# A GNN kernel's first gather loop: GpSimd's gather of source rows waits for VectorE's statistics of group t-2 in place of group t-4

## The chip, the core and the metric

The kernel runs on one core of a Trainium2 chip. The metric is device time in microseconds (us) of one execution, as the median of several; lower is better. The engines are called as the profile calls them: PE (TensorE), DVE (VectorE), ACT (ScalarE), POOL (GpSimd) and SP (SyncE, which here issues the plain DMAs). POOL issues the indirect DMAs, which gather one table row for each index.

## What is computed

Four graph layers run over the same graph of 50000 nodes with 128 features and 25000 edges that are sorted by destination. Each is wrapped in a layer norm with ReLU and a residual:

```python
h = relu(layernorm(x)); x = x + L0(h, edges)               # GCN, PReLU
h = relu(layernorm(x)); x = x + L1(h, edges, edge_weight)  # weighted sum, then a linear layer
h = relu(layernorm(x)); x = x + L2(h, edges)               # GAT with 4 heads, batch norm
h = relu(layernorm(x)); x = x + L3(h, edges)               # edge MLP, node MLP

def L0(x, edges, W, b, a):                  # the layer that the change touches
    src, dst = edges plus one self loop for each node
    norm = rsqrt(deg)[src] * rsqrt(deg)[dst]
    agg = segment_sum((x @ W)[src] * norm[:, None], dst) + b
    return where(agg >= 0, agg, a * agg)
```

## The kernel before

The program is a row of phases (prep, hist, first, second, project, softmax, attend, x3, mlp). The change is in `phase_first`, which computes L0. The edges stand in 200 tiles of 125 edges, each with one more row for the carry from the tile before; four tiles make a group, and so there are NGE = 50 groups, t = 0 to 49. Each engine runs its own loop over the groups and the engines meet at semaphores alone. One turn of such a loop (a body) also handles two dense blocks of node rows, so that all 50000 rows pass through in the same 50 bodies.

For a group t the work on its edges goes through the engines like this:

- POOL, L840 to L859, gathers the source rows into `Xs[t % 4]` (profile name a_xs) and then the destination nodes' own rows into `Xd[t % 4]` (a_xd), each as four indirect DMAs (`gather_rows`, whose instructions all carry line L533). For t below NR = 16 the source rows take eight DMAs: four from a small table of degrees and slots (t_R) and four from the input. From t = 16 on, four are enough, since SP has by then joined both into one table (t_XR). Every fourth group has no own-row gather on POOL; SP loads those rows.
- DVE, `body` at L958, does in this order: the index copies for group t+3 (L868, L869), the statistics of the dense rows (L883), the statistics of the gathered rows (L889), `dd` (L893, which adds one to `e_dd`), a part of the PReLU of group t-2 (L965), the means and variances (L898 to L908), a dense sum (L956), the scales (L915 to L923), the new rows of group t-2 (L975 `first_xo`, which adds one to `e_x1`), another dense sum, the selection matrices (L932) and the dense PReLU.
- ACT turns the rows of group t-1 into messages (L1036 `first_m` and `first_hd`, the semaphores e_m and e_hd) and copies the carry row from tile to tile (L993).
- PE multiplies and transposes, in a list written out without a loop.
- SP, L791 to L836, loads the dense rows of body t+1 (L799), stores finished rows (L819, L822), and in the first 13 bodies also builds the joined table: copies of 1000 KB (L827) and two narrow copies of 8-byte pieces a body (L830).

What makes POOL wait ahead of a gather is `gate`, a wait with an increment behind it. The order of the gates is the order of POOL's program: for group t first the indices (`e_idx`), then the gate on `e_dd`, then the gate on `e_m` for group t-4, then the source gathers, then the gate on `e_x1` for group t-4, then the own-row gathers. `e_dd` counts the groups whose `dd` is made, so that a wait for t-3 is met by group t-4 and a wait for t-1 by group t-2.

Of the kernel before, what the change touches and what calls it, by code (L numbers as in the profile page):

```python
# [60 lines left out]
def known(g):  # L61
    return isinstance(g, int)


def before(g, n):

    return known(g) and g < n


def there(g, n):  # L70

    return not known(g) or 0 <= g < n


def steps(eng, groups, depth, ahead, body, unroll=4):


    head = unroll * (-(-(depth - 1 + unroll) // unroll))
    main = head + unroll * ((groups - 1 - ahead - head) // unroll)
    for t in range(head):  # L80
        body(t, t % unroll)
    with eng.Fori(head // unroll, main // unroll) as i:
        for u in range(unroll):
            body(i * unroll + u, u)
    for t in range(main, groups + depth):
        body(t, t % unroll)
# [15 lines left out]
def gate(kp, eng, sem, value):  # L102


    eng.wait_ge(sem, value)
    eng.sem_inc(kp.s_gate, 1)


class Mem:
# [13 lines left out]
    def sem(self, name):  # L123
        s = self.marks.enter_context(self.nc.semaphore(f"{self.tag}_{name}"))
        self.sems.append(s)
        return s
# [403 lines left out]
def gather_rows(pool, dst, table, idx, s_rows, lo=0, hi=D):  # L530

    for q in range(GT):
        pool.indirect_dma_start(dst[:, q, lo:hi], None, table,  # L533
                                bass.IndirectOffsetOnAxis(ap=idx[:, q:q + 1], axis=0)).then_inc(s_rows, 16)
# [171 lines left out]
def phase_first(nc, m, kp, T, a):  # L706
# [49 lines left out]
    e_dd, e_sc, e_bi = sem("e_dd"), sem("e_scale"), sem("e_bias")  # L756
# [81 lines left out]
    @block.gpsimd  # L838
    def _(pool):
        def body(t, u):  # L840
            if not there(t, NGE):
                return
            gate(kp, pool, e_idx, t + 1)
            if not before(t, 4):
                gate(kp, pool, e_dd, t - 3)
            if not before(t, 4):
                gate(kp, pool, e_m, (t - 3) * GT)
            if before(t, NR):
                gather_rows(pool, Xs[u], T["R"], irs[u], s_rows[u], D, XR)
                if t >= 4:  # L850
                    gather_rows(pool, Xs[u], a["x"], irs[u], s_rows[u])
            else:
                gather_rows(pool, Xs[u], T["XR"], irs[u], s_rows[u], 0, XR)
            if u and not before(t, 4):
                gate(kp, pool, e_x1, t - 3)
                gather_rows(pool, Xd[u], a["x"], ird[u], s_rows[u])
            if known(t) and t == NR - 1:
                gate(kp, pool, kp.s_copied, 16 * PIECES)
                gate(kp, pool, kp.s_joined, 16 * PIECES)  # L859

        steps(pool, NGE, 10, 0, body)
# [1874 lines left out]
```

## Time and profile before

| what | value |
|---|---|
| time, median of 3 runs | 2582.53 us (2582.09 to 2582.92) |
| profiled execution, first to last instruction (span) | 3055.3 us |
| share of the span: PE, DVE, ACT, POOL busy | 67%, 67%, 57%, 43% |
| mean granted TensorE clock | 0.854 of full speed |
| stretch of `phase_first` in the span | about 200 to 970 us |

The profiled execution is known by its span alone; no time beside the span is given for it. The span is 472.8 us longer than the median of the runs without a profiler. A busy share is a mean over phases with different limits, and the rest of the text reads the stretch of `phase_first` by itself. In the profile's words, an instruction's idle time ends by a releaser: "issue" when nothing that the profile shows was waited for, "remote" when the semaphore's update is on record more than 1.5 us after the instruction that made it had ended.

### The profile page before, as it was taken

Reading aid. Unit: us, or ns where it says so; the run is one execution under the profiler, and the core shown is the slowest. Engines: PE = TensorE matmul, PEld = TensorE weight load, DVE = VectorE, ACT = ScalarE, POOL = GpSimd, SP = SyncE. Lnnn points to the kernel's source line nnn. Section 1 sums busy time; section 2 is a strip of 40 time slices with the busy share of each in tenths; the row PEclk is TensorE's granted clock in tenths of the full one; section 3 lists DMA queues with packets and bytes.
Section 4 is the critical chain, followed back from the end, with each engine's and each line's share of the span. In section 5 each row is a group of like instructions: output and inputs, shape, how many; then the busy total and the mean of one; then the engine's idle time right before and its main releaser. Section 6 shows DMA issues by size and latency. Waiting matters only on the chain. (4 is left out here: it accounts for less than half of the span.)

```text
span 3055.3 us, 48177 instructions
## 1 busy us (share of the span) xinstructions
PE 2047.6 (67%) x9715; PEld 1370.1 (45%) x9715; DVE 2049.9 (67%) x8012; ACT 1734.5 (57%) x4230; POOL 1305.4 (43%) x1309
## 2 busy tenths in 40 slices
PE   2235557667774455555767759966664888898997
PEld 0014445445443445545666734433332445454554
DVE  4375557777766778866656578868886665675664
ACT  1256558777775456656667724479996333333332
POOL 6525554554553655535554300000001566575574
PEclk9577779998888678777777879989998899999998
DMA  7938985544543556654444334459997533343341
GB/s 133 181 60 133 165 163 152 155 142 147 148 142 116 144 173 187 180 171 124 136 138 132 116 102 129 129 187 306 308 306 249 117 81 85 89 99 86 91 103 38
DMA packets 376243, 446.16 MB, mean 146 GB/s; under 512 B 103667, under 2 KB 225338, under 8 KB 376082
## 3 DMA queue, kind: packets, MB, share of 16 engines
q1 hardware_dynamic: 309970, 368.09, 44.1%
q0 software_dynamic: 59840, 74.08, 10.2%
q10 hardware_dynamic: 6272, 2.06, 0.4%
q8 instruction: 76, 1.25, 0.2%
q14 instruction: 85, 0.70, 0.1%
HBM read 288.86 MB, written 185.03 MB: 155 GB/s over the span
## 5 line engine op out<-in xcount | busy, mean ns | idle before, releaser
L533 POOL DMA_INDIRECT second_xs<-t_XX,second_irs x200 | 207.7, 1038 | 178.0 <-issue 70.1
L2437 POOL DMA_INDIRECT mlp_xs<-t_X,mlp_irs x200 | 203.3, 1017 | 173.3 <-issue 109.5
L2444 POOL DMA_INDIRECT out_dram<-mlp_ou,mlp_iro x200 | 216.6, 1083 | 103.6 <-issue 102.7
L2426 POOL DMA_INDIRECT mlp_bx<-t_X,k_bslot x2 | 2.0, 1016 | 597.9 <-POOLq L2710 597.6
L533 POOL DMA_INDIRECT o_xs<-t_XX,project_irs x184 | 184.0, 1000 | 168.0 <-ACT project_he L1643 99.2
L533 POOL DMA_INDIRECT a_xd<-in_x_dram,a_ird x152 | 153.0, 1007 | 232.1 <-DVE first_xo L975 195.1
L2485 DVE TENSOR_TENSOR_SCAN mlp_ms<-mlp_fm,mlp_ms,mlp_mm 128x500 f32<-128x500 f32 x98 | 121.8, 1256 | 140.9 <-ACT mlp_mm L2561 97.8
L2608 PE MATMUL mlp_ps_e<-mlp_h,mlp_we 128*128 128x504 f32 x400 | 193.0, 628 | 22.8 <-ACT mlp_h L2588 11.6
L2621 PE MATMUL mlp_ps_m<-mlp_e,mlp_wn 128*128 128x504 f32 x400 | 194.4, 610 | 0.0
L2305 PE MATMUL x_ps_o<-x_ht,x_wd 128*128 128x512 f32 (+1 forms) x198 | 117.3, 676 | 100.7 <-DVE x_ht L2202 84.1
L1119 PE MATMUL first_ps_carry<-first_m,k_S 126*126 126x128 f32 x400 | 98.2, 332 | 123.6 <-ACT first_m L993 88.5
L2561 ACT ACTIVATE mlp_mm<-mlp_ps_m,mlp_bn 128x500 f32<-128x500 f32 x100 | 66.4, 678 | 192.3 <-PE mlp_ps_m L2621 94.1
L1119 PEld LDWEIGHTS first_ps_carry<-first_m,k_S 126*126 126x126 f32 x400 | 75.0, 220 | 213.3 <-issue 213.2
L533 POOL DMA_INDIRECT a_xs<-t_XR,a_irs x136 | 137.8, 1013 | 74.5 <-issue 38.7
L1022 ACT ACTIVATE first_h<-first_x,first_nb,first_rs 128x128 f32<-128x128 f32 x391 | 159.9, 481 | 0.7 <-DVE first_nb L921 0.7
L1663 ACT ACTIVATE project_h<-project_x,project_nb,project_rm 128x128 f32<-128x128 f32 x391 | 155.3, 483 | 0.0
L2554 ACT ACTIVATE mlp_e<-mlp_ps_e,mlp_be 128x504 f32<-128x504 f32 x100 | 66.1, 677 | 147.8 <-remote 79.7
L1678 PE MATMUL project_ps_gram<-project_h 128*128 128x129 f32 (+1 forms) x782 | 132.6, 317 | 24.3 <-issue 20.9
L993 ACT ACTIVATE first_m<-first_ps_carry 1x128 f32<-1x128 f32 x199 | 50.9, 256 | 150.9 <-remote 139.9
L1678 PEld LDWEIGHTS project_ps_gram<-project_h 128*128 128x128 f32 (+1 forms) x782 | 120.8, 231 | 31.3 <-issue 24.9
L1326 ACT ACTIVATE second_hr<-second_xp,second_bi,second_rs 126x128 f32<-126x128 f32 x200 | 82.3, 482 | 83.6 <-DVE second_bi L1281 42.5
L883 DVE BATCH_NORM_STATS2 first_st<-first_x 128x6 f32<-128x128 f32 x391 | 81.7, 277 | 70.5 <-DMA first_x<-in_x_dram 49.7
(416 smaller groups left out, 6581.2 us busy)
## 6 DMA issues: line engine op xcount, KB each, us to landing
first_x<-in_x_dram SPq DMA_DIRECT2D x97, 256.0 KB
t_XX<-first_x SPq DMA_DIRECT2D x97, 256.0 KB
project_x<-t_XX SPq DMA_DIRECT2D x97, 256.0 KB
t_X<-x_x SPq DMA_DIRECT2D x97, 256.0 KB
out_dram<-x_ou SPq DMA_DIRECT2D x97, 256.0 KB
t_XR<-in_x_dram SPq DMA_DIRECT2D x23, 1000.0 KB
t_G<-second_g SPq DMA_DIRECT2D x50, 267.8 KB
t_XX<-first_xo SPq DMA_DIRECT2D x50, 252.0 KB
```

The costliest lines, as they stand in the source:

```text
L533: pool.indirect_dma_start(dst[:, q, lo:hi], None, table, bass.IndirectOffsetOnAxis(ap=idx[:, q:q + 1], axis=0)).then_inc(s_rows, 16)
L1022: ins = act.activation(Hh[2 * r + h][0:p, q, :], X[2 * u + h][0:p, q, :], ACT.Relu, bias=nb[r][0:p, c:c + 1], scale=rs[r][0:p, c:c + 1])
L1119: pe.matmul(psC[0:RW, 128 * q:128 * (q + 1)], s0, M[r][:, q, :], start=True, stop=True).then_inc(e_co, 1)
L1326: ins = act.activation(dst[:, q, :], x[:, q, :], ACT.Relu, bias=bi[k][:, w * GT + q:w * GT + q + 1], scale=rs[k][:, w * GT + q:w * GT + q ...
L1663: ins = act.activation(Hm[w][0:p, q, 0:128], X[2 * k + h][0:p, q, :], ACT.Relu, bias=nb[k][0:p, c:c + 1], scale=rm[k][0:p, c:c + 1])
L1678: ins = pe.matmul(psN[:, 0:129], Hm[w][0:p, q, 0:128], Hm[w][0:p, q, :], start=first, stop=final)
L2305: pe.matmul(featps(psO[s % 2], g), wd[:, :], feat(HTb[s % 2], g), start=True, stop=True).then_inc(s_o, 1)
L2437: pool.indirect_dma_start(Xs[u][:, q, :], None, T["X3"], bass.IndirectOffsetOnAxis(ap=irs[u][:, q:q + 1], axis=0)).then_inc(s_rows[u], 16)
L2444: pool.indirect_dma_start(out, bass.IndirectOffsetOnAxis(ap=iro[s][:, q:q + 1], axis=0), OU[s][:, q, :], None, bounds_check=N - 1, oob_is_ ...
L2485: dve.tensor_tensor_scan(Ms[r][:, h, 1:1 + E4], fm[f][:, :], Mb[r][:, h, :], init, ALU.mult, ALU.add).then_inc(s_ms, 1)
L2608: ins = pe.matmul(psE[h][:, 0:W4], we[:, w, h * 128:(h + 1) * 128], Hb[u][:, w, :], start=(w == 0), stop=(w == 1))
L2621: ins = pe.matmul(psM[h][:, 0:W4], wn1[:, w, h * 128:(h + 1) * 128], x, start=(w == 0), stop=(w == 2))
```

## The change

The gate of POOL's source gather of group t on `e_dd` moves from the value t-3 (statistics of group t-4) to t-1 (statistics of group t-2). Two `if` statements with one condition become one. The gate on `e_m` and all other gates stay. No instruction of any engine changes its place, and POOL's list of waits names the same semaphores in the same order; the value that one of them waits for is another.

```diff
             gate(kp, pool, e_idx, t + 1)
             if not before(t, 4):
-                gate(kp, pool, e_dd, t - 3)
-            if not before(t, 4):
+                gate(kp, pool, e_dd, t - 1)
                 gate(kp, pool, e_m, (t - 3) * GT)
             if before(t, NR):
                 gather_rows(pool, Xs[u], T["R"], irs[u], s_rows[u], D, XR)
```

## Rows read from the trace of the kernel before

**Rows 1.** Busy time, clock, DMA share of the phase's two stretches.

```profile
core 0: us, PE busy (x) PEld busy (x) DVE busy (x) ACT busy (x) POOL busy (x), PEclk, DMA share, GB/s
200.00:460.00 260.00, 142.06 (x646) 100.32 (x646) 139.59 (x575) 146.65 (x375) 150.12 (x149) 0.75 0.88 152
460.00:970.00 510.00, 359.69 (x1834) 251.14 (x1834) 368.86 (x1463) 394.26 (x1014) 237.97 (x236) 0.90 0.48 144
```

**Rows 2.** Waits of 200 to 460 us: total, times, longest.

```profile
DVE first_st L883 <- DMA first_x<-in_x_dram: 49.7, 11, 8.5
```

**Rows 3.** SP's narrow copies, line L830: ns minimum, median, maximum.

```profile
L830 SPq DMA_DIRECT2D t_XR<-t_R x25: 105/5236/7097, 203.1 to 435.0; - x25
```

**Rows 4.** Four bodies in a row, from one dd to the next.

```profile
640.50:651.80 11.30, 9.27 (x55) 6.32 (x53) 10.11 (x42) 11.30 (x30) 4.93 (x5) 1.00 0.57 186
651.80:666.60 14.80, 9.76 (x48) 6.71 (x48) 10.34 (x44) 10.35 (x28) 7.75 (x9) 0.88 0.46 139
666.60:682.00 15.40, 10.58 (x54) 7.47 (x52) 10.18 (x42) 11.29 (x29) 8.99 (x10) 0.89 0.46 134
682.00:698.60 16.60, 11.36 (x50) 8.35 (x50) 10.39 (x43) 10.83 (x29) 6.33 (x7) 0.79 0.47 139
```

**Rows 5.** Waits of 460 to 970 us: total, times, longest.

```profile
POOL a_xd L533 <- DVE first_xo L975: 141.3, 25, 9.2
ACT first_m L993 <- remote: 76.2, 28, 3.8
```

**Rows 6.** POOL in order of time, groups 27, 29 and 30.

```profile
609.74 1.00 POOL L533 DMA_INDIRECT a_xs<-t_XR,a_irs  x1 [0.30 <-issue]
613.64 1.00 POOL L533 DMA_INDIRECT a_xs<-t_XR,a_irs  x1 [0.30 <-issue]
618.99 1.00 POOL L533 DMA_INDIRECT a_xd<-in_x_dram,a_ird  x1 [4.35 <-DVE first_xo L975]
...
632.48 1.00 POOL L533 DMA_INDIRECT a_xs<-t_XR,a_irs  x1 [3.23 <-ACT first_m L1036]
...
645.65 1.00 POOL L533 DMA_INDIRECT a_xd<-in_x_dram,a_ird  x1 [8.27 <-DVE first_xo L975]
...
650.87 1.00 POOL L533 DMA_INDIRECT a_xs<-t_XR,a_irs  x1 [0.30 <-issue]
```

**Rows 7.** DVE in order of time: dd, new rows, next statistics.

```profile
609.86 0.85 DVE L889 BATCH_NORM_STATS2 first_st<-a_xs 126x6 f32<-126x128 f32 x4
611.46 0.15 DVE L893 TENSOR_TENSOR first_dd<-a_xs,k_dinvc 126x4 f32<-126x4 f32 x1
617.43 0.68 DVE L975 TENSOR_TENSOR first_xo<-a_xd,first_ps_e 126x512 f32<-126x512 f32 x1
...
640.32 0.15 DVE L893 TENSOR_TENSOR first_dd<-a_xs,k_dinvc 126x4 f32<-126x4 f32 x1
644.08 0.69 DVE L975 TENSOR_TENSOR first_xo<-a_xd,first_ps_e 126x512 f32<-126x512 f32 x1
664.81 0.85 DVE L889 BATCH_NORM_STATS2 first_st<-a_xs 126x6 f32<-126x128 f32 x4
```

**Rows 8.** DVE: dd of groups 12, 13, 47; statistics of groups 15, 49.

```profile
429.36 0.16 DVE L893 TENSOR_TENSOR first_dd<-a_xs,k_dinvc 126x4 f32<-126x4 f32 x1
441.76 0.15 DVE L893 TENSOR_TENSOR first_dd<-a_xs,k_dinvc 126x4 f32<-126x4 f32 x1
472.45 0.85 DVE L889 BATCH_NORM_STATS2 first_st<-a_xs 126x6 f32<-126x128 f32 x4
926.78 0.16 DVE L893 TENSOR_TENSOR first_dd<-a_xs,k_dinvc 126x4 f32<-126x4 f32 x1
945.20 0.85 DVE L889 BATCH_NORM_STATS2 first_st<-a_xs 126x6 f32<-126x128 f32 x4
```

**Rows 9.** POOL: last own-row gathers of groups 15 and 49.

```profile
457.67 1.00 POOL L533 DMA_INDIRECT a_xd<-in_x_dram,a_ird  x1 [0.31 <-issue]
935.61 1.00 POOL L533 DMA_INDIRECT a_xd<-in_x_dram,a_ird  x1 [0.30 <-issue]
```

**Rows 10.** DVE's only wait for gathered rows: group 0; that gather's last DMA.

```profile
204.25 0.99 POOL L533 DMA_INDIRECT a_xs<-t_R,a_irs  x1 [0.30 <-issue]
214.98 0.87 DVE L889 BATCH_NORM_STATS2 first_st<-a_xs 126x6 f32<-126x128 f32 x4 [9.68 <-DMA a_xs<-t_R,a_irs]
```

## The prediction

> **What bounds the kernel now.** I read the stretch of `phase_first` alone, first cut in two by the windows [rows 1]. From 200 to 460 us, where the joined table is still being built, the DMA engines are busy 0.88 of the time while DVE and ACT are busy for little more than half of it. From 460 to 970 us the DMA share is 0.48, ACT is busy 394 of 510 us and DVE 369. So the two stretches have different limits, and POOL, whose gathers the change holds back, is the busiest engine in the first only, by a small margin.
>
> In the first stretch the waits [rows 2] show DVE held by the load of the dense rows, 11 times, up to 8.5 us. That load stands in SP's queue behind the narrow copies, which take SP 5.2 us each, 25 of them [rows 3], two to a body. SP's queue sets this stretch.
>
> In the second stretch a body is one turn from `dd` to `dd`. Four bodies in a row take 11.3, 14.8, 15.4 and 16.6 us [rows 4]. In the shortest ACT is busy for the whole of it: that is the body's limit. In the three others ACT works the same 10.4 to 11.3 us and then stands idle for semaphore updates that come late ("remote", 76.2 us over the stretch [rows 5]). The short body is the one in which POOL issues only 5 gathers; the others have 9, 10 and 7. POOL itself waits, mostly with the own-row gather for the new rows of group t-4 (141.3 us, 25 times [rows 5]), so it is not the limit.
>
> **What the change moves.** It adds no instruction and takes none away: three gates stood ahead of a source gather and three stand there now. Its only cost is that a source gather may start later, and behind it in POOL's queue stand the own-row gather of the same group and everything of later groups. Who needs them is DVE's statistics of group t. So I replay POOL's queue with the new gate and ask what room is left ahead of those statistics.
>
> The prices: one gather DMA to the next takes 1.30 us (609.74 to 613.64 for three steps [rows 6]). From the end of the DVE instruction that opens a gate to POOL's start takes 0.88 us (617.43 + 0.68 = 618.11, POOL at 618.99 [rows 6, 7]); the new gate is the same sort of wait, so I take it there too.
>
> Group 27, as an ordinary late group: its source gather started at 609.74 and ended by about 614.7. `dd` of group 25 ended at 611.61, so it now starts at 612.5 and frees POOL at 617.7. The own-row gather started at 618.99 because of the new rows, and still does. The delay of 2.75 us ends in a wait that was there already: zero.
>
> Group 29, first after a group without an own-row gather: before, its source rows went early, at 632.48 [rows 6]. `dd` of group 27 ends at 640.47 [rows 7], so they go from 641.35 to 646.55, and the own-row gather moves from 645.65 to 646.55 and ends at 651.45. DVE's statistics of group 29 start at 664.81 [rows 7], 13.4 us later. The source gather moves by 8.9 us and the last rows by 0.9 us, all within that room: zero.
>
> The tight cases. Group 15 still has eight source DMAs: `dd` of group 12 ends at 429.52 [rows 8], so group 14 occupies POOL from 430.4 for 12 x 1.30 us until 446.0, and group 15, whose own gate is open by then, until 461.3 for its last DMA. That DMA ended at 458.67 before [rows 9], and the statistics start at 472.45 [rows 8]: room goes from 13.8 to 11.1 us. Group 49: `dd` of group 47 ends at 926.94, eight DMAs from 927.8 end at 937.9 instead of 936.6 [rows 8, 9], and the statistics start at 945.20: room goes from 8.6 to 7.3 us.
>
> How long do rows need to land after POOL's last DMA? The one wait of DVE for gathered rows bounds it from above: 9.7 us, at the crowded start (205.24 to 214.98 [rows 10]). From below the bound is zero, and 8.6 us at group 49 was enough without a wait. So group 15 keeps 1.4 us even at the worst landing, and group 49 would need a late stretch that lands as slowly as the crowded one. I take no wait, as no other group had one.
>
> A run without the profiler is shorter, so I repeat it with the shortest body, 11.3 us. From `dd` of group t-2 to the statistics of group t there are two bodies less 1.75 us (609.86 to 611.61 [rows 7]): 20.85 us. Gate and eight DMAs take 11.3 us of it, which leaves 9.6 us for landing; before, it was 4.30 (640.47 to 644.77 [rows 7]) + 0.88 + 5.2 = 10.4 us, which left 10.5. In the first stretch gate and twelve DMAs are 16.5 us, and with 9.7 us of landing a body would have to fall under 14.0 us to expose them; POOL's own 44 DMAs for four groups need 14.3 us a body in either kernel.
>
> The sum is 0. The profiled execution is known by its span, 3055.3 us, and sum against span is 3055.3; the median of the runs shown is 2582.5, 472.8 us less, so the profiler stretches this kernel, and late updates may be part of that stretch. The forecast is the median: 2582 us.
>
> What is hidden here is hidden by the wait for the new rows; if that cover were gone, the price is the 0.9 us of group 29 for each of 34 late groups, 31 us.
>
> **A rule that speaks against it.** The rows leave 11.1 us at the tightest early group, and no gather is waited for. The Trainium skill, "DMA: Bandwidth & Descriptors", section "Rules for kernel authors", advises to issue a DMA early and wait for it late, so that its fixed cost lies beside compute. By that rule the later issue is the worse one, and the sum would be that of rival 1 below, 2623 us, where the rows give 2582. The trace so far agrees with the rows: a gather costs nothing as long as its room is longer than its landing.
>
> **The rivals.**
>
> 1. Gathers land too late for the statistics (slower). Against it: rooms of 7.3 us and more, 13.4 us in an ordinary group. If a late group landed as slowly as the first, 9.7 us, then group 49's room would lack 2.4 us, at each second body of 34: 41 us, 2623. Chance 0.05. It decides when landing takes longer than 9.6 us at bodies of 11.3.
>
> 2. The short body is lost (slower). Where group 29 goes in one run of eight gathers from 641.35 on, the only body with few gathers gets eight of them, like its neighbours. If late updates come with long runs and the run without a profiler has them too, that body becomes 14.8 instead of 11.3 us: 3.5 us, 9 times in 34 late groups, 31 us: 2614. For it: the four bodies [rows 4]. Against it: the body from 682.0 on falls from 7 gathers to 4 by the same move, so the short body may only change its place. Also here, at a smaller price: in the first stretch the gathers fall on the loads that DVE waits for, at 1 us for 12 bodies, 12 us: 2594. That 1 us is an estimate, a fifth of a narrow copy. Chance of both 0.22. It decides when an updated semaphore is late in four bodies of four.
>
> 3. The runs are cut (faster). Own-row and source gathers of late groups stood back to back (645.65 to 650.87 is exactly four steps); now a source gather waits 1 to 3 us for `dd` behind the own rows. If that spares one of three long bodies, 3.5 us, 9 times: 2551. The same shift takes gathers out of SP's narrow copies in the first stretch: 1 us for 12 bodies, 2570. For it: the share of 0.88 there. Against it: the DMA work is the same, and gathers that leave one copy meet another. Chance 0.23.
>
> 4. No change that can be measured, because every delay ends in a wait that was there: 0.50.
>
> **How the numbers follow.** The likeliest case is the fourth, 2582, with a range of its own of 0.2% either way, 2577 to 2588; 0.2%, about 5 us, is what a measurement of this kernel can tell from no change. Faster is rival 3, 0.23; slower is rivals 1 and 2, 0.27. The range reaches to 2560, which takes in the smaller price of rival 3 and falls between its two, and to 2606, which takes in the smaller price of rival 2 and more than half of its larger one. Left out are about 0.08 below and 0.12 above.
>
> **What would show it.** If right: POOL's idle time ahead of source gathers is now ended by `dd` (L893) in nearly every group, some 1 to 3 us each and more after a group without own rows; the wait of the own-row gather for L975 shrinks by as much; DVE's statistics L889 still wait for no gather; SP's narrow copies still take about 5.2 us; ACT and DVE busy times are the same. Wrong in the way of rival 1: a row of L889 waiting for a_xs or a_xd. Rival 2: no body near 11.3 us in 460 to 970, and more "remote" time at ACT. Rival 3: less "remote" time, or shorter narrow copies, and a stretch that ends before 970.

## The result and the profile after

The changed kernel takes 2588.94 us (median of 5 runs, 2585.73 to 2594.12) beside 2582.09 us for the kernel before in the same runs (2579.21 to 2582.92). The ratio is 1.0029, with a 95% interval of 1.0018 to 1.0039. It is slower by 5 to 10 us, which is inside the predicted range and outside the predicted interval of no change.

One thing has to be known before profiles are compared. The profiled execution ahead of the prediction has a span of 3055.3 us. Profiles taken later of both kernels are not stretched in this way: that of the changed kernel spans 2584.0 us and its own time is 2585.73 us; one of the kernel before, unchanged, spans 2598.8 us with an own time of 2600.47 us, on another chip whose median is 2599.4 us. So the profiler does not stretch this kernel each time, as the prediction took it to. Lines of `kernel.py` behind the change have a number lower by one in all kernels but the one before. Below, "before" in rows is this later profile; where the rows shown ahead are meant, their group is named.

The first two lines of the page of the changed kernel:

```profile
span 2584.0 us, 48161 instructions
PE 1901.4 (74%) x9715; PEld 1277.0 (49%) x9715; DVE 2028.6 (79%) x8012; ACT 1727.2 (67%) x4230; POOL 1311.3 (51%) x1309
```

The two stretches of the phase, cut near `dd` of group 0, group 16 and group 49 (columns as in [rows 1]), first the changed kernel, then the kernel before, whose last window ends 0.6 us ahead of its `dd` of group 49:

```profile
155.40:400.30 244.90, 157.43 (x757) 111.11 (x758) 156.22 (x646) 168.62 (x434) 150.16 (x149) 0.83 0.87 169
400.30:751.60 351.30, 286.33 (x1644) 197.22 (x1644) 329.22 (x1340) 351.30 (x921) 225.34 (x225) 1.00 0.64 191
```

```profile
162.90:412.20 249.30, 155.02 (x757) 110.29 (x758) 155.66 (x647) 168.23 (x434) 149.55 (x149) 0.82 0.91 166
412.20:763.00 350.80, 285.86 (x1639) 196.77 (x1640) 329.12 (x1337) 350.80 (x920) 225.58 (x224) 1.00 0.64 191
```

In the late stretch ACT is busy the whole time in both kernels, 351.30 of 351.30 us and 350.80 of 350.80 us, and the granted clock is 1.00. From `dd` of group 16 to that of group 49 it takes 351.3 and 351.4 us: nothing was lost there. The first stretch is not longer in the changed kernel either, but that comparison is between two chips and is worth nothing at the size of this loss. So the waits have to tell.

Two of DVE's waits of the first stretch in the changed kernel (total, times, longest):

```profile
DVE first_st L882 <- DMA first_x<-in_x_dram: 65.4, 18, 8.6
DVE first_st L888 <- DMA a_xd<-in_x_dram,a_ird: 6.6, 2, 6.0
```

The first line answers to [rows 2]. The second is new: statistics of gathered rows that wait for POOL's own-row gather. The prediction said that no such line would come. In order of time, with `dd` of group 12 first, these are the statistics of groups 14 and 15 in the changed kernel:

```profile
349.26 0.15 DVE L892 TENSOR_TENSOR first_dd<-a_xs,k_dinvc 126x4 f32<-126x4 f32 x1
371.18 0.87 DVE L888 BATCH_NORM_STATS2 first_st<-a_xs 126x6 f32<-126x128 f32 x4 [0.57 <-DMA a_xd<-in_x_dram,a_ird]
387.45 0.87 DVE L888 BATCH_NORM_STATS2 first_st<-a_xs 126x6 f32<-126x128 f32 x4 [6.01 <-DMA a_xd<-in_x_dram,a_ird]
```

And POOL in the changed kernel: the first source DMA of group 14, the first source DMA of group 15, and the last own-row DMA of group 15 (which answers to [rows 9]):

```profile
350.36 1.00 POOL L533 DMA_INDIRECT a_xs<-t_R,a_irs  x1 [2.92 <-DVE first_dd L892]
...
366.67 0.99 POOL L533 DMA_INDIRECT a_xs<-t_R,a_irs  x1 [0.30 <-issue]
...
381.35 1.00 POOL L533 DMA_INDIRECT a_xd<-in_x_dram,a_ird  x1 [0.30 <-issue]
```

POOL opens group 14 at 350.36, 0.95 us after `dd` of group 12 has ended at 349.41. From there it issues 24 gathers without a pause, groups 14 and 15, until 382.35: 32.0 us. The rows need another 5.10 us to land, and DVE starts at 387.45, 6.01 us late.

The same places in the kernel before, DVE (`dd` of group 12, statistics of group 15) and POOL (first source DMA of group 14, first own-row DMA of group 14, last own-row DMA of group 15):

```profile
368.05 0.16 DVE L893 TENSOR_TENSOR first_dd<-a_xs,k_dinvc 126x4 f32<-126x4 f32 x1
399.67 0.85 DVE L889 BATCH_NORM_STATS2 first_st<-a_xs 126x6 f32<-126x128 f32 x4
```

```profile
357.92 1.01 POOL L533 DMA_INDIRECT a_xs<-t_R,a_irs  x1 [0.30 <-issue]
...
372.21 1.00 POOL L533 DMA_INDIRECT a_xd<-in_x_dram,a_ird  x1 [4.17 <-DVE first_xo L975]
...
391.79 1.00 POOL L533 DMA_INDIRECT a_xd<-in_x_dram,a_ird  x1 [0.30 <-issue]
```

Here POOL opened group 14 10.3 us before `dd` of group 12 had ended (357.92 against 368.21). That lead is what it lived on. It ended 6.9 us ahead of the statistics of group 15 (392.79 to 399.67), and there was no wait. With the new gate put into these rows: 368.21 + 0.95 + 24 x 1.30 = 400.4, plus 5.1 to land is 405.5, which is 5.8 us after 399.67; POOL's queue alone already ends behind that start. The delay of 11.2 us (the lead and 0.95) does end in part in a wait that was there, as the prediction had it: the own-row gather of group 14 waited 4.17 us in the kernel before, 3.87 more than the usual 0.30. The other 7.4 us reach the last DMA.

The bodies show where the price falls: from `dd` of group 12 to that of group 16, changed kernel, then kernel before (columns as in [rows 4]):

```profile
349.41:362.22 12.81, 10.81 (x46) 7.77 (x47) 10.33 (x43) 9.96 (x25) 9.14 (x9) 0.75 0.81 170
362.22:372.96 10.74, 8.44 (x50) 5.72 (x48) 10.00 (x42) 10.40 (x29) 8.49 (x8) 1.00 0.83 208
372.96:389.22 16.26, 9.79 (x57) 6.74 (x56) 10.08 (x42) 12.21 (x33) 11.34 (x11) 1.00 0.66 190
389.22:400.33 11.11, 8.70 (x43) 6.81 (x44) 10.09 (x43) 8.94 (x23) 7.96 (x8) 0.85 0.60 177
```

```profile
368.21:380.71 12.50, 10.10 (x45) 7.20 (x46) 10.13 (x42) 9.82 (x25) 6.67 (x7) 0.79 0.84 162
380.71:390.81 10.10, 7.93 (x49) 5.72 (x49) 9.93 (x42) 9.86 (x26) 7.66 (x9) 1.00 0.83 206
390.81:401.42 10.61, 8.65 (x51) 5.94 (x51) 9.98 (x42) 10.61 (x29) 8.17 (x9) 1.00 0.80 233
401.42:412.23 10.81, 8.84 (x51) 6.13 (x52) 10.15 (x43) 10.81 (x29) 6.51 (x7) 1.00 0.76 233
```

SP's narrow copies, which by the reading in the prediction set the bodies up to then, end there: in the changed kernel the last starts at 356.7 (the line's copies from 150 us on; ns minimum, median, maximum). No run takes them out, so that they set the pace is argued from this order alone.

```profile
L830 SPq DMA_DIRECT2D t_XR<-t_R x24: 784/5104/8502, 147.9 to 356.7; - x24
```

This line answers to [rows 3]; the median is 5.10 us after 5.24. The eight bodies before, `dd` of group 4 to `dd` of group 12, took 149.0 us or 18.6 each. Then they drop to between 10 and 11 us, 10 of which are DVE's own work, while groups 13 to 15 still cost POOL twelve DMAs each, 15.6 us. For two bodies the consumer is faster than POOL, and only a lead of POOL can cover that. In the third row of the changed kernel DVE's wait makes 10.6 us into 16.3.

### The profile page after: what moved, and what is told of

Same layout as the page of the kernel before. It is cut to its first block and busy times, and to the rows that moved or that the text cites. A ratio compares the mean times of both kernels' runs of the same rounds, so it can differ in the third digit from the quotient of the medians.

```text
span 2584.0 us, 48161 instructions
## 1 busy us (share of the span) xinstructions
PE 1901.4 (74%) x9715; PEld 1277.0 (49%) x9715; DVE 2028.6 (79%) x8012; ACT 1727.2 (67%) x4230; POOL 1311.3 (51%) x1309
## 5 line engine op out<-in xcount | busy, mean ns | idle before, releaser
L2436 POOL DMA_INDIRECT mlp_xs<-t_X,mlp_irs x200 | 213.3, 1066 | 78.9 <-issue 57.4
L2620 PE MATMUL mlp_ps_m<-mlp_e,mlp_wn 128*128 128x504 f32 x400 | 185.3, 586 | 0.0
L2607 PE MATMUL mlp_ps_e<-mlp_h,mlp_we 128*128 128x504 f32 x400 | 179.9, 593 | 7.4 <-DMA mlp_b<-in_L_gnn_b_n_dram 6.0
L1984 ACT ACTIVATE attend_m<-attend_ps_o 1x132 f32<-1x132 f32 x199 | 53.8, 270 | 121.7 <-PE attend_ps_o L2028 118.4
L1677 PE MATMUL project_ps_gram<-project_h 128*128 128x129 f32 (+1 forms) x782 | 116.7, 297 | 7.1 <-ACT project_h L1662 6.7
L2620 PEld LDWEIGHTS mlp_ps_m<-mlp_e,mlp_wn 128*128 128x128 f32 x400 | 76.0, 190 | 93.0 <-issue 93.0
L1118 PEld LDWEIGHTS first_ps_carry<-first_m,k_S 126*126 126x126 f32 x400 | 67.9, 200 | 103.2 <-issue 103.1
L2607 PEld LDWEIGHTS mlp_ps_e<-mlp_h,mlp_we 128*128 128x128 f32 x400 | 73.2, 193 | 79.7 <-issue 71.7
## 6 DMA issues: line engine op xcount, KB each, us to landing
t_XX<-first_xo SPq DMA_DIRECT2D x50, 252.0 KB
```

The costliest lines, as they stand in the source:

```text
L1677: ins = pe.matmul(psN[:, 0:129], Hm[w][0:p, q, 0:128], Hm[w][0:p, q, :], start=first, stop=final)
L2436: pool.indirect_dma_start(Xs[u][:, q, :], None, T["X3"], bass.IndirectOffsetOnAxis(ap=irs[u][:, q:q + 1], axis=0)).then_inc(s_rows[u], 16)
L2607: ins = pe.matmul(psE[h][:, 0:W4], we[:, w, h * 128:(h + 1) * 128], Hb[u][:, w, :], start=(w == 0), stop=(w == 1))
L2620: ins = pe.matmul(psM[h][:, 0:W4], wn1[:, w, h * 128:(h + 1) * 128], x, start=(w == 0), stop=(w == 2))
```

## The experiments

**Theory A**: the loss is the wait at group 15, made by the new gate at group 14 at this change of pace. **Rivals**: the gate costs in the late groups (34 groups, a few tenths of a microsecond each); the gate costs in groups 4 to 12, where the joined table is built; or the difference belongs to the run and not to the kernel.

Each kernel below differs from the kernel before in the value of one gate, unless the text says more; in all of them the two `if` statements are one. All were timed in five rounds against the kernel before on the same chip. The chips differ: the kernel before takes 2582 us on the chip of the result and on that of the gates at single groups and in between, and 2599 us on the others. So only ratios are compared.

**The kernel before, again.** No edit.

> The kernel before, unchanged, for a second profile of it and for the size of no change. All theories: ratio 1.000, its interval over 1, a span near 2580 us. What tells them apart is the room of group 15: theory A (the loss is POOL's lost lead at groups 14 and 15) expects that DVE's statistics of group 15 wait here for no gathered row or less than 1 us, where the changed kernel waits 6.0 us; theory B (late groups pay a little each) expects late bodies shorter than the 10.65 us of the changed kernel by 6.8/34 = 0.2 us; theory C (gathers meet SP's loads and narrow copies in the first stretch) expects bodies 4 to 13 shorter by 0.7 us each.

Measured: 2599.40 us, ratio 1.0007 [0.9997, 1.0018]. This is how far two runs of one kernel stand apart.

**The new gate in the late groups alone.**

```diff
-                gate(kp, pool, e_dd, t - 3)
+                gate(kp, pool, e_dd, t - 3 if before(t, NR) else t - 1)
```

> The new gate for groups 16 to 49 alone, the old one for 4 to 15. Theory A: same as before, within 1 us of it (2582). Theory B: all of the loss, about 2589. Theory C: same as before.

Measured: 2599.85 us, 1.0004 [0.9993, 1.0015]; `dd` of group 16 to `dd` of group 49 takes 351.5 us, and 351.4 in the kernel before on the same chip. No wait for the rows of group 15. The late groups pay nothing that can be measured.

**The new gate in the early groups alone.**

```diff
-                gate(kp, pool, e_dd, t - 3)
+                gate(kp, pool, e_dd, t - 1 if before(t, NR) else t - 3)
```

> The new gate for groups 4 to 15 alone, the old one from 16 on. Theory A: all of the loss, about 2589, with a wait of some 6 us of DVE for the own rows of group 15. Theory B: same as before, 2582. Theory C: all of the loss, about 2589, but spread over bodies 4 to 13.

Measured: 2603.33 us, 1.0021 [1.0011, 1.0032]. The wait is back, 5.1 us in groups 14 and 15. DVE's statistics of these groups:

```profile
389.60 0.87 DVE L888 BATCH_NORM_STATS2 first_st<-a_xs 126x6 f32<-126x128 f32 x4 [1.06 <-DMA a_xd<-in_x_dram,a_ird]
403.77 0.88 DVE L888 BATCH_NORM_STATS2 first_st<-a_xs 126x6 f32<-126x128 f32 x4 [4.01 <-DMA a_xd<-in_x_dram,a_ird]
```

**The changed kernel with groups 13 to 15 spared.** Run twice, on two chips.

```diff
-                gate(kp, pool, e_dd, t - 3)
+                gate(kp, pool, e_dd, t - 3 if known(t) and 13 <= t < NR else t - 1)
```

> The new gate for all groups but 13, 14 and 15, which keep the old one. Theory A: the loss is gone, about 2582 to 2583, and DVE does not wait for group 15. Theories B and C: nearly all of the loss stays, about 2588.

> The new gate for all groups but 13, 14 and 15 once more, beside the one before. Theory A: 1.0000 to 1.0007, no different from the second run of the kernel before. If another part costs something too: 1.0008 to 1.0015.

Measured: 2599.26 us, 1.0007 [0.9997, 1.0016], and on the other chip 2601.78 us, 1.0011 [1.0001, 1.0021]. In both the wait is gone and the body of group 15 is 10.6 us. The first cannot be told from no change. The second is above what was expected of it, and is the first sign that the wait may not be all.

**The new gate at group 14 alone, at 13 alone, at 15 alone.** With `t == 14` (then 13, 15) in one line:

```diff
-                gate(kp, pool, e_dd, t - 3)
+                gate(kp, pool, e_dd, t - 1 if known(t) and t == 14 else t - 3)
```

> The new gate for group 14 alone, the old one elsewhere. Theory A, replayed on the trace of the second profile of before: POOL's eight source DMAs go from 357.9 to 369.1, its own rows end at 384.4 and those of group 15 at 400.1, where the statistics would start at 399.7; with the 3.5 to 5.0 us of landing seen so far DVE waits 4 to 5.5 us: 1.0016 to 1.0021 of before. Theory C (contention over bodies 4 to 13): 1.000.

> The new gate for group 13 alone. Theory A, by the same replay: POOL is 7.4 us late with the own rows of group 13, but group 14 follows without a gate and group 15's own rows end at 396.4, 3.3 us ahead of its statistics: a wait of 0 to 1.7 us, 1.0000 to 1.0007. A theory in which each delayed group costs alike would give a third of the loss, 1.0009, for each of 13, 14 and 15.

> The new gate for group 15 alone. Theory A, by the same replay: the source gather goes from 377.5 to 381.6, the own rows end at 397.0, 2.7 us ahead of the statistics: a wait of 1 to 2.3 us, 1.0004 to 1.0009.

Measured: at 14, 2586.96 us against 2581.98, 1.0016 [1.0006, 1.0026]; at 13, 1.0007 [0.9998, 1.0017]; at 15, 1.0003 [0.9993, 1.0014]. One gate in one group of 50 makes the wait, and its ratio is clear of 1; those at 13 and 15 are not. POOL's first source DMA of group 14 and DVE's statistics of group 15, with the gate at 14 alone:

```profile
352.07 1.01 POOL L533 DMA_INDIRECT a_xs<-t_R,a_irs  x1 [10.10 <-DVE first_dd L892]
```

```profile
387.59 0.87 DVE L888 BATCH_NORM_STATS2 first_st<-a_xs 126x6 f32<-126x128 f32 x4 [5.13 <-DMA a_xd<-in_x_dram,a_ird]
```

At 13 alone the wait is 1.1 us: POOL opens group 14 only 0.97 us ahead of the end of `dd` of group 12, in place of about 10. At 15 alone it is 0.2 us, where 1 to 2.3 were expected.

**A gate in between**: the source gather of group t waits for the statistics of group t-3.

```diff
-                gate(kp, pool, e_dd, t - 3)
+                gate(kp, pool, e_dd, t - 2)
```

> Half the step: the gate waits for the statistics of group t-3, for all groups. Theory A: those of group 11 end at 348.7 and of group 12 at 368.2, ahead of POOL's start with groups 14 and 15 (357.9 and 377.5), so the gate is open when POOL comes to it and nothing is lost: 1.000, no wait for rows. If the loss grew with the strictness of the gate (theories B and C): about 1.0013.

Measured: 2583.32 us, 1.0001 [0.9991, 1.0010], no wait for rows at group 14 or 15. One group less of lead costs nothing that can be measured, two do.

**The changed kernel, again.** No edit; and beside it, on the same chip, the changed kernel without the own-row gather of group 15, which takes 4 x 1.30 = 5.2 us out of POOL's queue ahead of the wait and leaves the gate where it is:

```diff
-            if u and not before(t, 4):
+            if u and not before(t, 4) and not (known(t) and t == 15):
                 gate(kp, pool, e_x1, t - 3)
                 gather_rows(pool, Xd[u], a["x"], ird[u], s_rows[u])
```

(The counts of the semaphore that reports the rows were lowered to match; group 15 works on the rows that stood in the buffer.)

> The changed kernel, unchanged, beside the next one on the same chip. Theory A, from the waits for rows seen so far (6.6 us in the first profile of it, 5.1 with the early part alone): 1.0020 to 1.0030 of before, and a wait of DVE for the own rows of group 15 of 4 to 6 us. If more than that wait is lost, the ratio stays near 1.0029 while the wait is shorter.

> The changed kernel, with the four DMAs of group 15's own rows left out of POOL's queue; that group then works on the rows that stood in the buffer (the computation is changed there). Theory A (POOL's queue is late by its number of DMAs): the last DMA that group 15 waits for ends 5.2 us earlier, the wait shrinks to under 1 us, and the ratio falls to 1.0000 to 1.0008. If the rows are late because they land slowly, whatever POOL's queue does: a wait of several us stays, and 1.0015 or more.

Measured: 2605.17 us against 2598.75, 1.0026 [1.0015, 1.0036]; without the gather 2602.18 us, 1.0015 [1.0005, 1.0024]. The loss repeats. In the profile of the first the wait was only 2.3 us, where 4 to 6 were expected. Its last own-row DMA and its statistics of group 15:

```profile
399.94 1.00 POOL L533 DMA_INDIRECT a_xd<-in_x_dram,a_ird  x1 [0.30 <-issue]
```

```profile
403.62 0.87 DVE L888 BATCH_NORM_STATS2 first_st<-a_xs 126x6 f32<-126x128 f32 x4 [2.30 <-DMA a_xd<-in_x_dram,a_ird]
```

The rows were there 2.7 us after the last DMA's end (400.94), in place of 5.1: that is 2.4 of the 3.7 us between the two waits. POOL's queue ended 0.9 us sooner after `dd` of group 12, and DVE came 0.4 us later. The landing time is not one number: in the nine profiles in which group 15 waits it goes from 1.6 to 5.1 us. And this execution took 2607.16 us, above the median of its kernel, with the shortest wait of the three profiles of the changed kernel; that fits what was expected if more than the wait is lost.

Without the gather POOL's last DMA of group 15 goes at 392.18 and the statistics do not wait:

```profile
392.18 1.00 POOL L533 DMA_INDIRECT a_xs<-in_x_dram,a_irs  x1 [0.30 <-issue]
```

```profile
399.92 0.85 DVE L888 BATCH_NORM_STATS2 first_st<-a_xs 126x6 f32<-126x128 f32 x4
```

Replayed with the four own-row DMAs it would have ended at 398.4, and with 1.6 to 5.1 us to land DVE would have started 0.1 to 3.6 us late. So this run fits a wait that hangs on POOL's queue, but at the shortest landing there was little for it to take away. And the time did not come all the way back to 1.0000, the second sign that something else takes part.

**What the rest is.** The new gate in groups 13 to 15 alone (twice), in groups 4 to 12 alone, and the two kernels once more, the last four on one chip:

```diff
-                gate(kp, pool, e_dd, t - 3)
+                gate(kp, pool, e_dd, t - 1 if known(t) and 13 <= t < NR else t - 3)
```

```diff
-                gate(kp, pool, e_dd, t - 3)
+                gate(kp, pool, e_dd, t - 1 if known(t) and t < 13 else t - 3)
```

> The new gate for groups 13, 14 and 15 alone, the old one everywhere else: the counterpart of the run that spared them. Theory A: all of the loss, 1.0020 to 1.0029, the body from group 14 to group 15 at 13 to 16 us instead of 10.1 to 10.6. If another part of the change costs something too (the run without group 15's own rows kept 1.0015), this one shows 1.0010 to 1.0018 and the rest is elsewhere.

> The new gate stands in groups 4 to 12 alone; groups 13 on wait for t-4 as before. Theory A (the whole loss is the wait at group 15): no wait of DVE for gathered rows of group 15, body 14 to 15 at 10.1 to 10.6 us, ratio 1.0000 +- 0.0007. Rival (the gates of groups 4 to 12 cost 1 to 3 us of their own): the same body 14 to 15, but dd of group 4 to dd of group 13 longer by 1 to 3 us, and a ratio of 1.0004 to 1.0012.

> The kernel before, unchanged, as the measure of what this comparison can tell: ratio 1.0000 +- 0.0010 by both theories, body 14 to 15 at 10.1 to 10.6 us, no wait for the rows of group 15.

> The new gate stands in groups 13 to 15 alone. Both theories: DVE waits 2 to 6 us for the rows of group 15 and body 14 to 15 takes 13 to 16 us. Theory A: the ratio is that of the changed kernel beside it, 1.0018 to 1.0028. Rival: only the part of group 15, 1.0008 to 1.0016, and the ratio of groups 4 to 12 makes up the rest.

> The changed kernel, unchanged, for the other three to stand against: ratio 1.0018 to 1.0032, DVE waits 2 to 6 us for the rows of group 15. Theory A: equal to g3 within 0.0007. Rival: the sum of g1 and g3.

Measured: groups 13 to 15 alone 1.0008 [0.9998, 1.0019] and 1.0011 [1.0000, 1.0022]; groups 4 to 12 alone 1.0006 [0.9996, 1.0016]; the kernel before 0.9991 [0.9979, 1.0003]; the changed kernel 1.0015 [1.0003, 1.0026]. Groups 13 to 15 alone were expected at the full loss and fell short twice. By run times the last four do not decide: the changed kernel is within 0.0007 of groups 13 to 15 alone, as theory A asked, and it is also near the sum of the two parts (1.0017), as its rival asked. The wait of the last two kernels with the gate at 14, in rows, kernel with groups 13 to 15 alone and then the changed kernel:

```profile
401.13 0.87 DVE L888 BATCH_NORM_STATS2 first_st<-a_xs 126x6 f32<-126x128 f32 x4 [5.25 <-DMA a_xd<-in_x_dram,a_ird]
```

```profile
402.55 0.87 DVE L888 BATCH_NORM_STATS2 first_st<-a_xs 126x6 f32<-126x128 f32 x4 [5.32 <-DMA a_xd<-in_x_dram,a_ird]
```

All runs in one table. The two bodies are `dd` of group 13 to `dd` of group 15, worked out from these rows of each profile; the wait is that of statistics of groups 14 and 15 for own rows that POOL gathered.

| new gate in groups | ratio to before | two bodies, us | wait, us |
|---|---|---|---|
| none (two runs) | 1.0007, 0.9991 | 20.7, 20.7 | 0, 0 |
| 16 to 49 | 1.0004 | 20.7 | 0 |
| all but 13 to 15 (two runs) | 1.0007, 1.0011 | 20.6, 20.8 | 0, 0 |
| 4 to 12 | 1.0006 | 20.6 | 0 |
| all, gate at t-3's statistics | 1.0001 | 20.7 | 0 |
| 13 | 1.0007 | 21.9 | 1.1 |
| 15 | 1.0003 | 21.0 | 0.2 |
| 14 | 1.0016 | 27.0 | 5.1 |
| 13 to 15 (two runs) | 1.0008, 1.0011 | 23.4, 26.0 | 2.6, 5.3 |
| 4 to 15 | 1.0021 | 25.4 | 5.1 |
| all, no own rows of 15 | 1.0015 | 20.7 | 0 |
| all: the changed kernel (three runs) | 1.0029, 1.0026, 1.0015 | 27.0, 23.2, 26.6 | 6.6, 2.3, 6.0 |

The two right columns agree in each row: no profile without the gate at 13, 14 or 15 waits, and each profile with the gate at 14 does, except the one whose gather was left out. In the changed kernel the two bodies are longer by 6.3, 2.5 and 5.9 us, 4.9 in the mean; the mean ratio of 1.0023 is 6.0 us. So the wait is large enough for most of the loss. That it carries most is not shown. The gate at 14 alone has 1.0016, but by run times the gate in groups 13 to 15 alone stands at 1.0010 in the mean, and the gate in all but these, without the wait, at 1.0009. Over a longer stretch the profiles are divided. From `dd` of group 0 to `dd` of group 16, on the chips where the kernel before takes 2599 us, the five with the wait have a mean of 252.0 us (250.4 to 254.5) and the seven without it 250.2 (249.3 to 252.0); where it takes 2582 us, the two with the gate at 14 have 242.8 and 245.0, and the three with a wait of 1.1 us or less 235.5 to 238.0. The difference is 1.8 us on the one and 7.0 on the other.

**What stays open**: the kernels with the gate but without the wait do not stand at 1.0000. The three that have it in groups 4 to 12 and spare 13 to 15 are at 1.0006, 1.0007 and 1.0011, a mean of 2 us. The profiles show no place for it. From `dd` of group 0 to `dd` of group 13 the seven profiles with the gate in groups 4 to 12, on the chips where the kernel before takes 2599 us, have a mean of 217.9 us (215.3 to 220.6), and the five with the old gate there 217.8 (215.1 to 219.2). DVE's waits for the dense rows, from `dd` of group 0 to that of group 16, are the same too: 75.0 us in the mean of the seven and 75.3 in that of the five. From `dd` of group 4 to that of group 13 the kernel with the gate in groups 4 to 12 alone took 171.4 us and the kernel before on the same chip 169.9, as the rival asked, but over all these profiles the means are 170.0 and 169.6. And the two runs of the kernel before differ from each other by 1.0007 to 0.9991. Ratios of about 1.001 are at the limit of what these runs can tell from no change, and whether the gate costs another 1 to 3 us in the early groups was not settled.

## Why the prediction was wrong

**The step that failed** is the room of group 15: "room goes from 13.8 to 11.1 us", with no wait in the sum. Between `dd` of group 12 and the statistics of group 15 the prediction had 42.9 us (429.52 to 472.45 [rows 8]); the kernel before needs 31.5 us for the same three bodies when it is not stretched (368.21 to 399.67). POOL's part was priced rightly: 0.88 us for the gate (measured 0.95) and 1.30 us a DMA (32.0 us for 24, 31.2 predicted). Gate, 24 DMAs and 5.1 us of landing are 37.2 us: less than 42.9, more than 31.5. Gate and DMAs alone, 32.9 us as measured in the changed kernel, are more than 31.5 too, so that some wait was due however fast the rows land. The term was 0 and measured 2.3 to 6.6 us. Behind it stands one inference: that the 472.8 us between span and median are the profiler's, and that rooms read from that one stretched execution still hold.

The time of 2588.94 us lies in the range by luck. The range was drawn for the smaller prices of rivals 2 and 3, gathers that fall on SP's loads and copies in the first stretch or come clear of them, and DVE's waits for the dense rows show neither (75.0 us with the new gate in groups 4 to 12, 75.3 without).

**Why the check on shorter bodies did not catch it.** The prediction repeated the replay with 11.3 us a body for the late groups, where it holds. For the first stretch it asked for bodies under 14.0 us, and put that aside since "POOL's own 44 DMAs for four groups need 14.3 us a body in either kernel". That is a mean over four groups. It bounds the pace of many bodies, and not of the two that POOL has worked ahead for. The check also took the twelve DMAs of one group against two bodies, where group 15 has 24 ahead of it within three. With its lead of 10.3 us POOL let through two bodies of 10.1 and 10.6 us, and the change is exactly what takes the lead away.

**The weighed rule.** The Trainium skill, "DMA: Bandwidth & Descriptors", section "Rules for kernel authors", speaks for issuing early and waiting late. The trace agrees with its direction at one group, where the issue moved from 10.3 us ahead of `dd` of group 12 to 0.95 us behind it and 6.0 us of wait appeared; at 34 late groups the issue moved too and nothing was lost that can be measured (1.0004). So the price of 2623 us that was worked out for it, a wait in each second late body, was far too high.

**Late groups.** Right: no delay shows in the time. Group 49 in the changed kernel, last own-row DMA and statistics, which answer to [rows 9] and [rows 8]:

```profile
741.73 1.00 POOL L533 DMA_INDIRECT a_xd<-in_x_dram,a_ird  x1 [0.30 <-issue]
```

```profile
749.94 0.85 DVE L888 BATCH_NORM_STATS2 first_st<-a_xs 126x6 f32<-126x128 f32 x4
```

The room is 7.2 us, as was forecast (7.3), and there is no wait.

**What should end POOL's idle time.** Right in kind, not in size: the wait of the own-row gather is replaced by one ahead of the source gather. The waits of the late stretch, first before and then after, which answer to [rows 5]:

```profile
POOL a_xd L533 <- DVE first_xo L975: 46.2, 8, 5.8
```

```profile
POOL a_xs L533 <- ACT first_m L1035: 45.8, 9, 5.8
```

The row of after names ACT, not `dd`. Order of time shows that it is `dd`: `dd` of group 23 (start 474.98) ended at 475.14, and POOL starts the source rows of group 25 1.01 us later, the distance at which it starts behind `dd` elsewhere (0.95 at group 14). The other eight of these waits end 0.94 to 1.04 us behind a `dd` as well. Eight of the nine are of 5.0 to 5.8 us and fall on the first group after one without own rows; ahead of the other source gathers of this stretch POOL is idle for 1.0 us or less, where 1 to 3 us in nearly every group were forecast.

```profile
476.15 1.00 POOL L533 DMA_INDIRECT a_xs<-t_XR,a_irs  x1 [5.68 <-ACT first_m L1035]
```

```profile
474.98 0.16 DVE L892 TENSOR_TENSOR first_dd<-a_xs,k_dinvc 126x4 f32<-126x4 f32 x1
```

**The landing time.** Bounded from above by group 0's wait, and that bound held: the rows of group 15 take 1.6 to 5.1 us to land where DVE waits for them, and group 0 again waits 9.41 us (answers to [rows 10]):

```profile
153.60 0.87 DVE L888 BATCH_NORM_STATS2 first_st<-a_xs 126x6 f32<-126x128 f32 x4 [9.41 <-DMA a_xs<-t_R,a_irs]
```

**The rivals.** Rival 1 has the right mechanism, gathers that land too late for the statistics, but in the wrong place (late groups, group 49) and at 41 us. The larger prices of rivals 2 and 3 rested on long and short bodies [rows 4]; those are not there in the later profiles. Three late bodies in a row of the changed kernel:

```profile
442.97:453.81 10.84, 8.79 (x51) 6.08 (x52) 10.12 (x43) 10.84 (x29) 8.21 (x9) 1.00 0.68 203
453.81:464.44 10.63, 8.66 (x51) 5.95 (x52) 10.02 (x43) 10.63 (x29) 7.79 (x9) 1.00 0.64 199
464.44:475.14 10.70, 8.74 (x51) 6.03 (x52) 10.05 (x43) 10.70 (x29) 4.61 (x5) 1.00 0.63 189
```

The last has 5 gathers and the others 9, and ACT is busy for the whole of all three.

## What to carry to other kernels

When a gate on a producer moves later, replay its queue at the place where the consumer changes pace, not in the mean: a producer whose work for one step is longer than the consumer's step lives on its lead, and the gate is the lead. Take durations of instructions from a profile that is stretched, but not distances between them; where the span and the time without a profiler differ by 18%, a room of 11 us is not one. When a wait appears, put the change into one group at a time: here the gate at one group of 50 makes the wait, and the gate one group looser costs nothing that can be measured (1.0001). A wait that is shown in one profile need not be the whole loss: here the time did not come all the way back when the wait was gone.

## What the runs showed of the hardware

The first profile of before spans 3055.3 us where later ones of the same kernel span 2598.8 and 2598.3 us. ACT's 76.2 us of "remote" waits [rows 5] do not appear in the waits of the late stretch in these, nor in the changed kernel's; the same late bodies, 11.3 to 16.6 us in the first profile [rows 4], take 10.6 to 10.8 us, and the granted clock there is 1.00 instead of 0.90 [rows 1]. Single instructions kept their length (a gather 1.00 us, statistics 0.85 us). What stretched that one execution was not found.

Own-row gathers at the end of a run of 24 took 5.1 us from the end of the last DMA on POOL to DVE's start in the first profile of the changed kernel, 2.7 and 4.4 us in the two others, and 1.6 to 4.5 us in the other kernels in which DVE waited for them. What sets it was not found. In the kernel before 6.9 us at the same place, and 7.2 us at group 49 in the changed one, were enough without a wait.
